# Expert attention with two bank pairs, selections two outputs ahead, and paired remainder products in the prologue

**Profiler page.** One profiled execution on the slowest core, in us unless ns is written; L12 is line 12 of the kernel. 1 busy time (PEld: TensorE's weight loads), 2 busy tenths in 40 slices (PEclk: granted clock), 3 DMA queues, 4 the chain that ended last, 5 costly groups with the idle time before them and its releaser, 6 DMA issues.

```text
span 542.0 us, 11228 instructions
## 1 busy us (share of the span) xinstructions
PE 503.2 (93%) x3997; PEld 348.5 (64%) x4002; DVE 337.3 (62%) x960; ACT 271.7 (50%) x955; POOL 107.8 (20%) x236
## 2 busy tenths in 40 slices
PE   7999799999999999999898889797999999999986
PEld 3555478888888888878333234485877664666663
DVE  0355478898988888796553223456884555576632
ACT  2556588888876777776001112312865333343431
POOL 0000101111124121310200001605221011245243
PEclk8999999999999999999999899999999999999999
DMA  8900400000000000000000000000000000000000
GB/s 234 346 3 2 155 2 2 1 2 2 2 0 2 2 1 2 0 2 2 0 1 0 1 1 0 1 1 0 2 1 2 1 1 1 3 2 2 22 2 20
DMA packets 5286, 11.22 MB, mean 21 GB/s; under 512 B 912, under 2 KB 3312, under 8 KB 4848
## 3 DMA queue, kind: packets, MB, share of 16 engines
q1 hardware_dynamic: 4416, 9.88, 5.7%
q10 hardware_dynamic: 816, 0.64, 0.5%
HBM read 9.99 MB, written 0.52 MB: 19 GB/s over the span
## 4 chain that ended last, share of the span: by engine, by line
PE 80%; DVE 10%; issue 4%; ACT 3%; DMA 1%; POOL 1%; SPq 0%; POOLq 0%; DVEq 0%; ACTq 0%
PE psum L531 12%; PE psum L598 10%; PE psum L578 5%; PE psum L1075 5%; PE psum L1481 4%; PE psum L1556 3%; PE psum L1082 3%; PE psum L1408 3%; PE psum L599 3%; PE psum L1395 2%; PE psum L274 2%; PE psum L1030 2%; PE psum L1257 2%; PE psum L295 2%; PE psum L309 2%
## 5 line engine op out<-in xcount | busy, mean ns | idle before, releaser
L556 ACT ACTIVATE E<-psum,nm 128x154 f32<-128x154 f32 x288 | 110.2, 396 | 48.4 <-DVE nm L546 24.8
L531 PE MATMUL psum<-G,xT 128*128 128x308 f32 x256 | 82.2, 428 | 1.8 <-ACT E L556 1.0
L598 PE MATMUL psum<-VOM,PT 128*128 128x128 f32 x576 | 76.4, 275 | 0.5 <-DVE X L617 0.4
L598 PEld LDWEIGHTS psum<-VOM,PT 128*128 128x128 f32 x576 | 70.0, 192 | 1.0 <-DVE X L617 1.0
L556 ACT ACTIVATION_READ_ACCUMULATOR E<-psum,nm 128x1 f32 x288 | 60.5, 210 | 0.0
L568 DVE TENSOR_TENSOR NM<-E,rr 128x512 f32<-128x512 f32 x72 | 50.0, 694 | 2.5
L585 ACT ACTIVATE PT<-psum 128x640 f32<-128x640 f32 x72 | 50.6, 703 | 1.6 <-PE psum L579 1.6
L531 PEld LDWEIGHTS psum<-G,xT 128*128 128x128 f32 x256 | 41.8, 190 | 12.0 <-issue 6.1
L578 PE MATMUL psum<-cf_sb,NM 128*128 128x128 f32 x288 | 43.7, 274 | 4.0 <-ACT PT L585 3.2
L578 PEld LDWEIGHTS psum<-cf_sb,NM 128*128 128x128 f32 x288 | 33.8, 140 | 19.3 <-issue 9.0
L1075 PE MATMUL psum<-w_sb 128*128 128x512 f32 x64 | 35.5, 640 | 9.5 <-DVE w_sb L1098 9.5
(11 more groups left out here) (258 smaller groups left out, 964.2 us busy)
## 6 DMA issues: line engine op xcount, KB each, us to landing
w_sb<-in_w SPq DMA_DIRECT2D x1, 2056.0 KB, 7.3
w_sb<-in_w SPq DMA_DIRECT2D x1, 1610.0 KB, 13.9
w_sb<-in_w SPq DMA_DIRECT2D x7, 192.0 KB, 7.4
w_sb<-in_w SPq DMA_DIRECT2D x4, 256.0 KB, 7.2
w_sb<-in_w SPq DMA_DIRECT2D x1, 1024.0 KB, 10.8
cb_sb<-in_cbf SPq DMA_DIRECT2D x1, 992.0 KB, 15.0
X<-in_x SPq DMA_DIRECT2D x1, 512.0 KB, 13.1
rows_sb<-in_rows ACTq DMA_DIRECT2D x1, 396.0 KB, 4.7
```

The source lines that it names most:

```text
L531: mm = pe.matmul(dst, lhs, G[l % 2][:, t // TPB, h:h + 2, :], start=True, stop=(l != 1))
L556: a = act.activation(E[:, u % 2, j, 0:KEYS], sview(u)[j // 2][:, (j % 2) * KEYS:(j % 2 + 1) * KEYS], ACT.Exp, bias=nm[:, u % 2, j:j + 1], ...
L598: pe.matmul(o, PT[:, u % 2, j, :], VOM[l % 2][:, t // TPB, 4 * g + j, :], start=(g == 0 and j == 0), stop=False)
```

**Starting point.**

- time, median of 3 (range): 541.77 us (540.77 to 542.72)
- profiled execution, its own time: 544.47 us
- its span, granted clock: 542.0 us, 0.994
- TensorE products busy: 503.2 us, 93%
- VectorE busy: 337.3 us, 62%
- ScalarE busy: 271.7 us, 50%
- chain that ended last: TensorE 80%, VectorE 10%, issue 4%, ScalarE 3%

**Computes.**

```python
q = x @ Wq; k = context @ Wk; v = context @ Wv      # layers 0, 1: 16 heads of 64
out = softmax(q k^T * scale) v @ Wo + bo
...
# layer 1, feed-forward
rw = gating(h)                                        # weights of 16 experts
q = einsum('bte,bted->btd', rw, einsum('btc,ecd->bted', h, q_proj))   # k and v alike
...
a = softmax(causal(q k^T / 8)) v                      # 64 wide
out = einsum over experts e of rw[e] * (a @ o_proj[e])
x = x + tanh(g_ffn[1]) * out
```

**Patch.** In the prologue the keys lie without a gap between the sequences (308 columns in place of 320), V has three buffers, and the 32-column products of two blocks are issued together, in four row groups, after the odd block. In the second sequence's products VectorE does each softmax slot one pair of experts later. In the second half layer 2's context products use banks 2 and 3, layer 3's banks 4 and 5, the two units banks 4/5 and 2/3; selections and weightings go two outputs ahead into four buffers; outputs 0 to 6 fill slots 3 to 6; and the next layer's four preparation steps stand beside outputs 9 to 12.

```diff
     KT = sb("KT", [P, 2, B, KPAD])
-    VT = sb("VT", [P, 2, B, KPAD])
+    VT = sb("VT", [P, 3, B, KPAD])
     st6 = sb("st6", [P, 2, 6])
...
+    def keys(n):
+        return KT[:, n % 2, :, :].rearrange("p b k -> p (b k)")[:, 0:B * KEYS].rearrange("p (b k) -> p b k", b=B)
...
     def pe_pre16(pe):
         def kv(n):
...
                 r = slice(64 * j, 64 * j + 64)
-                mm = pe.matmul(bank[2 + j][:, 0:B * KEYS], w(f"wqT{l}", 128, 128 * blk)[r, :], KT[r, n % 2, :, 0:KEYS],
+                mm = pe.matmul(bank[2 + j][:, 0:B * KEYS], w(f"wqT{l}", 128, 128 * blk)[r, :], keys(n)[r, :, :],
                                start=True, stop=True)
...
                 pe.wait_ge(S["vom_sb"], n)
-            if n >= 2 and blk % 2 == 0:
-                pe.wait_ge(S["vor_sb"], n // 2)
             for b in range(B):
...
                     wo = w(f"wo{l}", 128, 128 * blk)[r, :]
-                    pe.matmul(bank[4 + 2 * j][:, b * C:(b + 1) * C], VT[r, n % 2, b, 0:P], wo, start=True, stop=True)
-            for b in range(B):
-                for j in range(2):
-                    r = slice(64 * j, 64 * j + 64)
-                    q = 32 * (2 * (blk % 2) + j)
-                    mm = pe.matmul(bank[5 + 2 * j][q:q + 32, b * C:(b + 1) * C], VT[r, n % 2, b, P:KPAD],
-                                   w(f"wo{l}", 128, 128 * blk)[r, :], start=True, stop=True)
+                    mm = pe.matmul(bank[4 + 2 * j][:, b * C:(b + 1) * C], VT[r, n % 3, b, 0:P], wo, start=True, stop=True)
+            if blk % 2:
+                if n >= 3:
+                    pe.wait_ge(S["vor_sb"], n // 2)
+                for b in range(B):
+                    for h in range(4):
+                        m, r = n - 1 + h // 2, slice(64 * (h % 2), 64 * (h % 2) + 64)
+                        mm = pe.matmul(bank[5 + 2 * (h % 2)][32 * h:32 * h + 32, b * C:(b + 1) * C], VT[r, m % 3, b, P:KPAD],
+                                       w(f"wo{l}", 128, 128 * (m % HEAD2))[r, :], start=True, stop=True)
             mm.then_inc(S["vo_psum"], 1)
     def act_pre16(act):
...
                 act.wait_ge(S["g_psum"], n - 1)
-            act.activation(KT[:, n % 2, :, :], bank[0][:, 0:B * KPAD].rearrange("p (b k) -> p b k", b=B), ACT.Copy,
+            act.activation(keys(n), bank[0][:, 0:B * KPAD].rearrange("p (b k) -> p b k", b=B)[:, :, 0:KEYS], ACT.Copy,
                            scale=SCALE[n // HEAD2]).then_inc(S["kt_sb"], 1)
...
     def dve_pre16(dve):
         def vt(n):
             dve.wait_ge(S["kv_psum"], n + 1)
-            if n >= 2:
+            if n >= 3:
                 dve.wait_ge(S["vo_psum"], n - 1)
-            dve.tensor_copy(VT[:, n % 2, :, :], bank[1][:, 0:B * KPAD].rearrange("p (b k) -> p b k", b=B)).then_inc(S["vt_sb"], 1)
+            dve.tensor_copy(VT[:, n % 3, :, :], bank[1][:, 0:B * KPAD].rearrange("p (b k) -> p b k", b=B)).then_inc(S["vt_sb"], 1)
...
+    KV_BANK = {2: 2, 3: 4}
+    UNIT_BANK = [4, 2]
...
     def pe_pre1_kv(pe, l):
         n = KV0[l]
-        if n > 2 * HEAD2:
-            pe.wait_ge(S["kt_sb"], n)
-            pe.wait_ge(S["vt_sb"], n)
-        pe.wait_ge(S["vom_sb"], 16 + KM0[l])
-        pe.wait_ge(S["vor_sb"], 8 + KM0[l])
+        kbank, vbank = bank[KV_BANK[l]], bank[KV_BANK[l] + 1]
         if l == 2:
+            pe.wait_ge(S["vom_sb"], 16)
+            pe.wait_ge(S["vor_sb"], 8)
             pe.wait_ge(S["ys_ready"], OUT1)
-        pe.matmul(bank[2][:, 0:B * KPAD], wc(f"wk{l}"), wc("ctx"), start=True, stop=True)
+        else:
+            pe.wait_ge(S["vom_sb"], 17)
+            pe.wait_ge(S["vor_sb"], 9)
+        pe.matmul(kbank[:, 0:B * KPAD], wc(f"wk{l}"), wc("ctx"), start=True, stop=True)
         if l == 2:
-            pe.matmul(bank[3][:, 0:B * KPAD], wc("wv2"), wc("ctx"), start=True, stop=True).then_inc(S["kv_psum"], 1)
+            pe.matmul(vbank[:, 0:B * KPAD], wc("wv2"), wc("ctx"), start=True, stop=True).then_inc(S["kv_psum"], 1)
             return
         for b in range(B):
-            pe.matmul(bank[3][:, 2 * b * C:(2 * b + 1) * C], wc("ctx", P, b * KPAD), wc("wv3"), start=True, stop=True)
+            pe.matmul(vbank[:, 2 * b * C:(2 * b + 1) * C], wc("ctx", P, b * KPAD), wc("wv3"), start=True, stop=True)
         for b in range(B):
             for j in range(4):
-                mm = pe.matmul(bank[3][32 * j:32 * j + 32, (2 * b + 1) * C:(2 * b + 2) * C], wc("ctx", KREM, b * KPAD + P), wc("wv3"),
+                mm = pe.matmul(vbank[32 * j:32 * j + 32, (2 * b + 1) * C:(2 * b + 2) * C], wc("ctx", KREM, b * KPAD + P), wc("wv3"),
                                start=True, stop=True)
...
             pe.wait_ge(S["wom_sb"], l - 1)
-        pe.wait_ge(S["vom_sb"], 16 + KM0[l] + k)
-        pe.wait_ge(S["vor_sb"], 8 + KM0[l] + k)
-        pe.matmul(bank[2][:, :], VT[:, n % 2, b, 0:P], WOM[:, :], start=True, stop=True)
+        if k == 0:
+            pe.wait_ge(S["q1_sb"], 2)
+            pe.wait_ge(S["k1_sb"], 2)
+            pe.wait_ge(S["vt1_sb"], 2)
+        pe.matmul(bank[UNIT_BANK[k]][:, :], VT[:, n % 2, b, 0:P], WOM[:, :], start=True, stop=True)
         for j in range(4):
-            mm = pe.matmul(bank[3][32 * j:32 * j + 32, 0:C], VT[:, n % 2, b, P:KPAD], WOM[:, j * C:(j + 1) * C], start=True, stop=True)
+            mm = pe.matmul(bank[UNIT_BANK[k] + 1][32 * j:32 * j + 32, 0:C], VT[:, n % 2, b, P:KPAD], WOM[:, j * C:(j + 1) * C], start=True, stop=True)
         mm.then_inc(S["vo_psum"], 1)
     def act_pre1_kv(act, l):
...
         bias = w("bk3") if l == 3 else 0.0
-        act.activation(KT[:, n % 2, :, :], bank[2][:, 0:B * KPAD].rearrange("p (b k) -> p b k", b=B), ACT.Identity,
+        act.activation(KT[:, n % 2, :, :], bank[KV_BANK[l]][:, 0:B * KPAD].rearrange("p (b k) -> p b k", b=B), ACT.Identity,
                        bias=bias).then_inc(S["kt_sb"], 1)
     def act_pre1_unit(act, l, k):
...
         act.wait_ge(S["vo_psum"], 16 + KM0[l] + k + 1)
-        act.activation(VOM[l % 2][:, b, 4 * g:4 * g + 4, :], bank[2][:, :].rearrange("p (h c) -> p h c", h=4), ACT.Copy).then_inc(S["vom_sb"], 1)
+        act.activation(VOM[l % 2][:, b, 4 * g:4 * g + 4, :], bank[UNIT_BANK[k]][:, :].rearrange("p (h c) -> p h c", h=4), ACT.Copy).then_inc(S["vom_sb"], 1)
     def pool_pre1_wo(pool):
...
             vrow = row("bv3").unsqueeze(1).to_broadcast([P, 2 * B, C])
-            dve.tensor_tensor(V3S[:, :, :, :].rearrange("p b m c -> p (b m) c"), bank[3][:, :].rearrange("p (n c) -> p n c", c=C), vrow, ALU.add).then_inc(S["vt_sb"], 1)
+            dve.tensor_tensor(V3S[:, :, :, :].rearrange("p b m c -> p (b m) c"), bank[KV_BANK[l] + 1][:, :].rearrange("p (n c) -> p n c", c=C), vrow, ALU.add).then_inc(S["vt_sb"], 1)
         else:
-            dve.tensor_copy(VT[:, n % 2, :, :], bank[3][:, 0:B * KPAD].rearrange("p (b k) -> p b k", b=B)).then_inc(S["vt_sb"], 1)
+            dve.tensor_copy(VT[:, n % 2, :, :], bank[KV_BANK[l] + 1][:, 0:B * KPAD].rearrange("p (b k) -> p b k", b=B)).then_inc(S["vt_sb"], 1)
     def pool_pre1_g2(pool):
...
     def dve_pre1_unit(dve, l, k):
...
         dve.wait_ge(S["vo_psum"], 16 + KM0[l] + k + 1)
-        dve.tensor_copy(VOR[l % 2][:, b, g, :], bank[3][:, 0:C]).then_inc(S["vor_sb"], 1)
+        dve.tensor_copy(VOR[l % 2][:, b, g, :], bank[UNIT_BANK[k] + 1][:, 0:C]).then_inc(S["vor_sb"], 1)
...
     def first2(eng, kind, o):
-        if o in (10, 11, 13, 15):
-            prepare(eng, kind, [2], (10, 11, 13, 15).index(o) - 5)
+        if 9 <= o <= 12:
+            prepare(eng, kind, [2], o - 14)
     def first3(eng, kind, b, k):
...
                 gate(dve, "dve", 1, 1, e)
-            elif e % 2:
-                dve_f1_slot(dve, 0, e // 2)
+            elif e % 2 and e > 1:
+                dve_f1_slot(dve, 0, e // 2 - 1)
         dve.wait_ge(S["qkv_psum"], 8 * (b + 1))
...
-    FILL = {0: ("kv2",), 1: ("unit0",), 2: ("unit1", "kv3"), 3: (0, 1), 4: (2, 3), 5: (4, 5), 6: (6, 7)}
...
+    FILL = {0: ("kv2",), 1: ("unit0", "unit1"), 2: ("kv3", "ahead"), 3: (0, 1), 4: (2, 3), 5: (4, 5), 6: (6,)}
     def fill(eng, kind, s):
...
                 {"pe": pe_pre1_unit, "act": act_pre1_unit, "dve": dve_pre1_unit}[kind](eng, 2, int(what[4]))
+            elif what == "ahead":
+                for o in range(2):
+                    if kind == "pe":
+                        pe_f1_select(eng, o)
+                    if kind == "dve":
+                        dve_f1_out(eng, o)
             elif kind == "pe":
...
             elif kind == "dve":
-                dve_f1_out(eng, what)
+                dve_f1_out(eng, what + 2)
     def f1_second(eng, kind):
...
         for s in range(7):
-            if s < 6:
-                fill(eng, kind, s)
+            fill(eng, kind, s)
             slot(eng, 1, s)
-            if s == 6:
-                fill(eng, kind, s)
-        for o in range(8, 16):
+        for o in range(7, 16):
             if kind == "pe":
...
             if kind == "dve":
-                dve_f1_out(eng, o)
-                if o == 9:
```

(26 more changed lines are left out.)

**Forecast.** The prediction took TensorE to bound the kernel in every stretch touched (93% busy), so only its gaps and own work counted: 5 + 0.5 + 3.5 + 1 + 1.5 = 11.5 us off 541.77, giving 530.3 us, range 526.0 to 535.5.

**After the run.** New time over old: 0.968, so faster.

The changed kernel takes 525.74 us (median of 4, 525.24 to 526.02), against 541.77 us before the prediction and 542.25 us when that kernel was run beside it: a ratio of 0.968, with a 95% interval of 0.962 to 0.974.

A forecast was written before the change was run, and what follows sets the result against it.

The forecast's parts named there:

- I take 5 us: Second sequence's products: softmax steps one pair later close TensorE's waits for weightings, 5.5 us over five places; 5 us counted.
- 0.5 us for the clock: Second sequence's products: after one gap two products take 1.78 us where 1.12 is usual; may cure itself, 0.5 counted.
- 3.5 us for its gaps: Second half: two bank pairs and selections two ahead should close 3.5 of 4.4 us of TensorE's gaps.
- 1 for the preparation: Next layer's preparation, moved to outputs 9 to 12: about 1 us off 3.3 between last output and first scores.
- I count 1.5 us, not 4: Prologue: pairing 32-column products saves about 0.5 us in each of eight pairs, but ScalarE limits it; 1.5 us counted.
- The limit behind it: Prologue, block after the paired products: ScalarE's four copies of 1.53 us, then scores and keys, become the limit.
- The way to be slower: Softmax steps reach TensorE late at seven slots, gaps reopen, two more low-clock stretches: about 545 us; chance of slower 0.03.

**Why the prediction was right in its direction and too small.**

**The main cause.** The prediction took 11.5 us off the time (530.3 us, 526.0 to 535.5); 16.0 came off. VectorE's order in the second sequence's products gave about half of the gain. In the kernel before, VectorE took its work in the order of issue: it stood waiting for the attention's results and did a softmax step (a maximum in four places, a scaling in two) before it took the weighting that TensorE needed next. TensorE waited for both, six times, 6.46 us in all. With the softmax step one pair of experts later that stage falls from 41.0 to 31.4 us and TensorE is never idle in it. That change alone, made in the kernel before, took 534.93 us beside 543.22; taken out of the changed kernel it gave 534.43 us in place of 525.74. So 8.3 to 8.7 of some 16 us are its own.

**Where the sum failed: "I take 5 us" for this order, and 0.5 us for the clock.** These terms were too small: the stage gave 9.6 us. It did so in three parts: 6.46 us of gaps, about 1.3 us of overlap and 1.8 us of clock.
- There were six gaps and not five. The first, 0.98 us at 296.2 us, lay ahead of the stretch that the prediction had looked at.
- A closed gap gave back more than its idle time. From one pair's first product to the next, 6.18 us became 4.72, though the gap in it was 1.24 us; 5.36 became 4.50 around a gap of 0.65, and 5.59 became 4.22 around one of 1.10. That is 0.21 to 0.27 us more for each of these three, about 1.3 us for six. Most of it is lost overlap: ahead of the gap of 1.24 us the slot's last product ran out alone, 0.23 us, and without the gap the next product starts 0.06 us after that one has started.
- The low clock went from this stage, for 1.8 us. Before, behind the third gap, two products took 1.78 and 1.89 us instead of 1.12 and 1.02, and a selection 0.63 instead of 0.38, at a granted clock of 0.66 from 308 to 313 us: part of that stretch ran at the lower of the two levels, 1.2 GHz. With the old order put back it returned behind the same gap; the traces of all six kernels with the new order have this stage in 31.4 or 31.5 us at 1.00. The Trainium skill ("TensorE: Matmul & The Clock Gate", section "What's actually happening") has the clock set by how busy TensorE has lately been. The trace agrees as far as it goes: TensorE had been idle three times, for 0.98, 1.11 and 1.24 us, when the clock fell, and without the gaps it did not fall in this stage.

**That the kernel as a whole gained by the clock is not shown.** Two of fourteen later executions of the kernel before, without traces, had a granted clock of 1.000 over their whole span (540.76 and 540.92 us); so it seems that the same gaps do not always bring the low clock. And the changed kernel has it elsewhere: its granted clock is 0.63 from 60 to 64 us, behind a stretch in which TensorE was busy for 2.30 of 4 us, where the kernel before was busy for 2.29 of 4 and stayed at 1.00. Over the whole span the profiled executions have 0.994 before and 0.993 after. At one granted clock (0.997, two executions of either kernel) the new order alone is still worth 8.2 us, which is nearly its gaps and their overlap (7.8).

**The second half, 3.5 us for its gaps and 1 for the preparation: right in kind, short by 1.5.** The stage fell from 40.6 to 34.6 us, and with the second half alone put back it was 40.7. TensorE's idle time gave 4.4 us, nearly the 4.5 forecast for both; its products got 1.6 us shorter besides, and that was not in the sum. Seven waits fewer at 0.22 us each make 1.6, so this is of the same size as the overlap above. With the second half put back the time rose by 4.9 us. What the earlier preparation alone is worth was not tried; in the traces the way from the end of the last output to layer 2's first scores fell from 3.3 to 1.6 us, and one wait of 0.46 us moved in among the outputs.

**The prologue, "I count 1.5 us, not 4": too small.** The pairing saves 0.56 us in a pair of blocks. The limit behind it was named rightly (TensorE does wait for ScalarE's keys in the block after the four copies), but that wait is only about 0.2 us long. A pair went from 6.39 to 6.02 us, 3.0 us over eight; the first scores come 3.3 us later with the prologue put back, and the time rose by 2.6 us. That the gain comes from four row groups of a bank beside each other is shown: with the same sixteen records on two groups a pair took 6.43 us. The Trainium skill ("TensorEngine Tiling (Array Packing)", section "Tiling Modes") says that tiles of 64 rows by 32 columns work independently of each other. The trace agrees: eight such products on four column tiles held TensorE for 0.57 us, and on two for 1.00.

**The way to be slower**, softmax steps late at every slot, did not come about. The slots had a whole pair of experts, which is 4.2 to 5.4 us long and not the 3.2 of the prediction, for a maximum, an exponential and the copies, and TensorE waited for none of them.

**How the stages and the time go together.** The spans of the two traces differ by 18.1 us and the medians by 16.0. The profiled execution of before explains it: it took 544.47 us, 2.7 more than its median, while that of after took 525.86, 0.1 more. The three changed stages fell by 9.6, 6.0 and 4.7 us (of the last, 3.3 belong to the change); the stretch between the first scores and the second sequence's products grew by 0.4 us, and the rest behind layer 2's first scores from 166.8 to 168.6 us, with a granted clock of 0.98 in its last 100.5 us. In the six other traces that rest took 167.1 to 167.8 us. Taken out one by one, the three parts cost 8.7, 4.9 and 2.6 us, 16.2 together, against a changed kernel that was measured at another time; the one to three executions of each with a granted clock of 0.997 give 7.9, 4.9 and 3.1.

**What to carry to other kernels.**

Where the work that the bottleneck needs stands behind a side chain in another engine's order, the bottleneck waits for both: if a gap is as long as one operation of a side chain plus the needed one (0.56 and 0.69 us for a gap of 1.24 here), move the side chain behind it and give it a whole period to finish. Count a gap on the bottleneck as its idle time plus the overlap that it breaks (0.2 us here), and look for a lowered clock behind it, but do not count on the clock, which may fall elsewhere; and count the gaps over the whole stage, not in a window of it. Products of few output columns were worth collecting here until they filled all four groups (0.57 us for eight, where four had taken 0.56), but check what empties the banks: it took back 0.2 of 0.56 us.

**What the runs showed that I had not expected.**

The low clock came back at the same place with the same gaps: in the traces of the kernel before and of the changed one with the old order the first product behind the third gap took 1.78 and 2.07 us instead of 1.1. The sixteen records of the paired products took 0.65 us in either order of issue, also where four products that alternate between two groups stand first; what took longer was eight products on two groups alone (1.00 us to the next products).
